# Cross attention with an FFN on one core: maxima turned before negation, a head's six chunks added in one reduction, contexts split in the first stage

### What is the reference?

```python
# B, SQ, SK, D, H = 8, 224, 750, 512, 16
xn = layernorm(x)
q, k, v = proj(xn, wq, bq), proj(ctx, wk, bk), proj(ctx, wv, bv)     # 16 heads of 32
scores = einsum('bhqd,bhkd->bhqk', q, k) / sqrt(32)
probs  = softmax(scores, axis=-1)
x = x + einsum('bhqk,bhkd->bhqd', probs, v).reshape(B, SQ, D) @ wo.T + bo
y = layernorm(x)
h = silu(fp4_linear(y, w_gate)) * fp4_linear(y, w_up)    # both operands quantised in blocks of 16
x = x + fp4_linear(h, w_down)
```

### What was edited?

Maxima: TensorE turns `mx` itself (8 rows). ScalarE reads the bank with scale -1 into `row_hi`, VectorE then makes `row_lo` from the same bank and `row_hi`; two DMAs send them. The two VectorE negations go. Sums: VectorE adds a head's six chunks with one reduction over a strided view instead of three additions; it takes the last two heads of group 1 (before: the last one), and in each unit it takes one early maximum ahead of the last head's sum. Contexts: the fourth chunk of each context's low part goes from VectorE to GpSimd; the first context is split in `prepare`; the low parts of the key and value weights go from VectorE to GpSimd. For that, `kstack` is two tensors, half of its rows of ones are written in `attend`, and the waits for the stores of queries move from the end of `prepare` into `attend`.

```diff
@@ prepare, sync: at its end
-            sp.wait_ge(item_stored, 16)
-            sp.wait_ge(first_ctx_loaded, 16)
-            sp.wait_ge(q_stored[0], 32 * (B // 2))
-            sp.wait_ge(q_stored[1], 32 * (B // 2 - 1) + 32 * G)
@@ prepare, gpsimd
-            for g in range(G):
+            for g in range(G // 2):
                 for h in range(HG):
                     wait(pool, stack_ready, g * HG + h)
-                    pool.memset(kstack[96:STACK, g, h, :].bitcast(F32), 1.0).then_inc(stack_ready, 1)
-            pool.wait_ge(stack_ready, G * HG)
+                    pool.memset(early_kstack[96:STACK, g, h, :].bitcast(F32), 1.0).then_inc(stack_ready, 1)
+            pool.wait_ge(stack_ready, G // 2 * HG)
+
+            def weights_lo(n):
+                k, c = divmod(n, KC)
+                pool.wait_ge(w_hi_ready, n + 1)
+                nc.gpsimd.tensor_tensor((wk_lo, wv_lo)[k][:, c, :], wraw_kv[:, k, c],
+                                        (wk_hi, wv_hi)[k][:, c, :].bitcast(F32), ALU.subtract)
+
+            for n in range(KC + 2):
+                weights_lo(n)
             quant.ratios(pool, 0, 0, wt[:, :], 512)
+            for n in range(KC + 2, 2 * KC):
+                weights_lo(n)
             quant.values(pool, 0, 0, wt[:, :], 512)
+            for c in (0, 2):
+                pool.wait_ge(ctx_hi_ready, c + 1)
+                nc.gpsimd.tensor_tensor(ctx_lo[:, c, :], ctx_raw[:, c, :], ctx_hi[:, c, :].bitcast(F32),
+                                        ALU.subtract).then_inc(ctx_lo_ready, 1)
@@ prepare, scalar
+                if b == B - 2:
+                    act.wait_ge(first_ctx_loaded, 16)
+                    for c in range(KC):
+                        nc.scalar.activation(ctx_hi[:, c, :], ctx_raw[:, c, :], ACT.Copy
+                                             ).then_inc(ctx_hi_ready, 1)
@@ prepare, vector
-                if b < 4:
-                    weights_lo(b)
...
+            for c in (1, 3):
+                dve.wait_ge(ctx_hi_ready, c + 1)
+                nc.vector.tensor_tensor(ctx_lo[:, c, :], ctx_raw[:, c, :], ctx_hi[:, c, :].bitcast(F32),
+                                        ALU.subtract).then_inc(ctx_lo_dve, 2)
@@ attend
-        POOL_HEADS, DVE_HEADS = (HG, 3, 3, 3), (0, 1, 1, 1)
+        POOL_HEADS, DVE_HEADS = (HG, 2, 3, 3), (0, 2, 1, 1)
@@ attend, sync
             load_items(0)
+            sp.wait_ge(q_stored[0], 32 * (B // 2))
+            sp.wait_ge(q_stored[1], 32 * (B // 2 - 1) + 32 * G)
@@ attend, gpsimd
-                for c in (0, 2) if isinstance(b, int) and b == 0 else range(KC - 1):
+                for c in range(KC):
...
-            split_ctx(0)
+            pool.wait_ge(q_stored[0], 32 * (B // 2))
+            pool.wait_ge(q_stored[1], 32 * (B // 2 - 1) + 32 * G)
+            pool.wait_ge(item_stored, 16)
+            for g in range(G // 2):
+                for h in range(HG):
+                    wait(pool, ones_ready, g * HG + h)
+                    pool.memset(late_kstack[96:STACK, g, h, :].bitcast(F32), 1.0).then_inc(ones_ready, 1)
@@ attend, scalar
-                nc.scalar.activation(mrow[:, :], max_turned, ACT.Copy).then_inc(mrow_ready, 1)
-
-            split_ctx(0)
+                nc.scalar.activation(row_hi[:, :], max_turned, ACT.Copy, scale=-1.0).then_inc(row_hi_ready, 1)
@@ attend, vector
-            def head_sums(b, g, h, part):
...
-            def negate(V):
...
+            def head_sums(b, g, h):
+
+                dve.wait_ge(pv_done, b * G + g)
+                dve.wait_ge(probs_ready, b * (G * PAIRS) + (PAIRS * g + HALF * h + HALF))
+                nc.vector.reduce_sum(half_sum[:, h, 0:SQ], probs[:, h, :].rearrange("p (c q) -> p q c", q=SQ),
+                                     AX.X).then_inc(dve_sums_ready, 1)
+
+            def row_rest(V):
+
+                dve.wait_ge(row_hi_ready, V + 1)
+                nc.vector.scalar_tensor_tensor(out=row_lo[:, :], in0=max_turned, scalar=-1.0,
+                                               in1=row_hi[:, :].bitcast(F32), op0=ALU.mult,
+                                               op1=ALU.subtract).then_inc(mrow_ready, 1)
...
-                        elif op == "scores" and g > 0 and at == [HG - 1, 1]:
-                            head_sums(b, g, HG - 1, 0)
+                        elif op == "turn":
+                            row_rest(b * G + (g + 1))
+                        elif op == "head" and POOL_HEADS[g] <= at[0] < HG - 1:
+                            head_sums(b, g, at[0])
...
+                    if has_early(g, last):
+                        early_maxima(b * G + (g + 2), range(1))
                     if g > 0:
-                        head_sums(b, g, HG - 1, 1)
+                        head_sums(b, g, HG - 1)
                     if has_early(g, last):
-                        early_maxima(b * G + (g + 2), range(EARLY))
-                    if g == 0 and not last:
-                        split_ctx_end(b + 1)
+                        early_maxima(b * G + (g + 2), range(1, EARLY))
@@ attend, tensor
             def turn_maxima(V):
-                pe.wait_ge(neg_ready, V + 1)
+                pe.wait_ge(max_ready, V * (2 * HG) + 2 * HG)
 
                 wait(pe, mrow_ready, V)
-                nc.tensor.transpose(max_turned, neg[:, :], identity[0:QT, 0:QT]
+                nc.tensor.transpose(max_turned, mx[:, :], identity[0:QT, 0:QT]
                                     ).then_inc(mT_done, 1)
```

More of the change, by code:

```diff
@@ L182, in make_identity, with prepare @@
                        base=0, pattern=[[-1, P]], channel_multiplier=1).then_inc(ready, 1)
-def prepare(nc, x, wqT, bq, wkT, wvT, w_items, wk_hi, wk_lo, wv_hi, wv_lo, q_s, w_s, kstack, qstack,
-            ctxT, ctx_raw):
+def prepare(nc, x, wqT, bq, wkT, wvT, w_items, wk_hi, wk_lo, wv_hi, wv_lo, q_s, w_s, early_kstack,
+            ctxT, ctx_raw, ctx_hi, ctx_lo, ctx_hi_ready, ctx_lo_ready, ctx_lo_dve, q_stored, item_stored):
     with ExitStack() as ctx:
@@ L199, in prepare @@
         X_SLOTS = 3
-        wraw = sb("wraw", [P, 3, KC, D])
+        qst_hi, qst_lo = sb("qst_hi", [P, 2, G, SQ], F32R), sb("qst_lo", [P, 2, G, SQ], F32R)
+        w_T = sb("w_T0", [P, KC, P])
+        wraw_kv, wraw_q = sb("wraw_kv", [P, 2, KC, D]), sb("wraw_q", [P, KC, D])
         wq_hi, wq_lo = sb("wq_hi", [P, KC, D], F32R), sb("wq_lo", [P, KC, D], F32R)
@@ L206, in prepare @@
         xT_hi, xT_lo = sb("xT_hi", [P, 2, KC, SQ], F32R), sb("xT_lo", [P, 2, KC, SQ], F32R)
-        qst_hi, qst_lo = sb("qst_hi", [P, 2, G, SQ], F32R), sb("qst_lo", [P, 2, G, SQ], F32R)
         identity, eps = sb("identity0", [P, P]), sb("eps0", [QT, 1])
-        wt, w_T = sb("wt0", [P, 512]), sb("w_T0", [P, KC, P])
+        wt = sb("wt0", [P, 512])
         quant = Quantiser(nc, sb, sem, "w0", 512, 1)
@@ L225, in prepare @@
         q_done, q_hi_ready, q_lo_ready = sem("q_done"), sem("q_hi_ready"), sem("q_lo_ready")
-        q_stored = [sem("q_stored0"), sem("q_stored1")]
-        item_loaded, item_T, item_copied, item_stored = (sem("item_loaded0"), sem("item_T0"),
-                                                         sem("item_copied0"), sem("item_stored0"))
+        item_loaded, item_T, item_copied = sem("item_loaded0"), sem("item_T0"), sem("item_copied0")
         first_ctx_loaded = sem("first_ctx_loaded")
@@ L242, in _ @@
             for c in range(KC):
-                sp.dma_start(wraw[:, 0, c], wqT[c * P:(c + 1) * P, :]).then_inc(wq_loaded[c], 16)
+                sp.dma_start(wraw_q[:, c], wqT[c * P:(c + 1) * P, :]).then_inc(wq_loaded[c], 16)
             sp.dma_start(bq_sb[:, :], bq).then_inc(bq_loaded, 16)
@@ L247, in _ @@
             for k, w in ((1, wkT), (2, wvT)):
-                sp.dma_start(wraw[:, k], w.rearrange("(c p) n -> p c n", p=P)).then_inc(w_loaded[k], 16)
+                sp.dma_start(wraw_kv[:, k - 1], w.rearrange("(c p) n -> p c n", p=P)).then_inc(w_loaded[k], 16)
             sp.dma_start(wt[:, :], w_items[0]).then_inc(item_loaded, 16)
@@ L304, in weights_hi @@
                     act.wait_ge(w_loaded[k + 1], 16)
-                    nc.scalar.activation((wk_hi, wv_hi)[k][:, c, :], wraw[:, k + 1, c], ACT.Copy
+                    nc.scalar.activation((wk_hi, wv_hi)[k][:, c, :], wraw_kv[:, k, c], ACT.Copy
                                          ).then_inc(w_hi_ready, 1)
@@ L311, in _ @@
                 act.wait_ge(wq_loaded[c], 16)
-                nc.scalar.activation(wq_hi[:, c], wraw[:, 0, c], ACT.Copy).then_inc(wq_hi_ready, 1)
+                nc.scalar.activation(wq_hi[:, c], wraw_q[:, c], ACT.Copy).then_inc(wq_hi_ready, 1)
             x_hi(0)
@@ L366, in x_lo @@
                         xT_hi[:, b % 2, :, s].bitcast(F32), ALU.subtract).then_inc(xT_lo_ready, 1)
[L368 to L373, removed]
             norm(0)
@@ L377, in _ @@
                 dve.wait_ge(wq_hi_ready, c + 1)
-                nc.vector.tensor_tensor(wq_lo[:, c], wraw[:, 0, c], wq_hi[:, c].bitcast(F32),
```

(111 more changed lines are left out.)

4 lines of the change are left out of this document (removed).

### What did one profiled run look like?

The page is one execution under the profiler, slowest core; times in us unless marked ns, Lnnn a source line. Parts: engine busy times, 40 slices in busy tenths (PEclk is TensorE's granted clock), DMA queues, the critical chain, the costliest instruction groups (busy, mean ns, idle before and its releaser), DMA issues. The chain is left out here.

```text
span 1131.5 us, 21124 instructions
## 1 busy us (share of the span) xinstructions
PE 1045.3 (92%) x7004; PEld 874.3 (77%) x7004; DVE 799.3 (71%) x1215; ACT 515.9 (46%) x964; POOL 550.6 (49%) x452
## 2 busy tenths in 40 slices
PE   5977999999999999999999998387999999999996
PEld 5876888778778787787787866276888888888885
DVE  6946688677787886877878865588666666666643
ACT  3432554654645546546455445544333333333321
POOL 4010765864756658647566567244333333333311
PEclk9988999999999999999999997599999999999998
DMA  8666265364453652634536336610212122111000
GB/s 275 194 181 148 74 180 150 81 168 112 128 159 101 175 152 76 170 112 126 162 100 175 100 96 208 218 56 29 66 57 68 64 65 73 56 56 56 28 19 28
DMA packets 93213, 128.48 MB, mean 114 GB/s; under 512 B 13680, under 2 KB 52976, under 8 KB 93168
## 3 DMA queue, kind: packets, MB, share of 16 engines
q1 hardware_dynamic: 93168, 127.90, 39.2%
HBM read 63.53 MB, written 27.23 MB: 80 GB/s over the span
## 5 line engine op out<-in xcount | busy, mean ns | idle before, releaser
L920 DVE TENSOR_REDUCE mx<-max_banks 112x1 f32<-112x752 f32 x256 | 231.3, 933 | 77.4 <-PE max_banks L1027 77.0
L858 ACT ACTIVATE probs<-score_bank 125x448 f32<-125x448 f32 x384 | 202.9, 541 | 95.9 <-PE score_bank L1048 92.2
L1027 PE MATMUL max_banks<-kstack,qstack 96*112 96x376 f32 x512 | 137.5, 360 | 20.4 <-DVE mx L920 10.8
L1048 PE MATMUL score_bank<-qstack,kstack 98*125 98x224 f32 x768 | 152.3, 287 | 3.0 <-DMA qstack<-mrow 1.4
L1048 PEld LDWEIGHTS score_bank<-qstack,kstack 98*125 98x125 f32 x768 | 131.9, 191 | 22.5 <-ACT probs L858 7.0
L95 PE MATMUL gu_banks<-w_hi,yT_hi 128*128 128x512 f32 (+1 forms) x336 | 126.2, 376 | 2.5 <-DVE raw_buf L1525 2.5
L97 PE MATMUL gu_banks<-w_hi,yT_lo 128*128 128x512 f32 (+1 forms) x336 | 124.7, 371 | 0.0
L769 POOL TENSOR_TENSOR half_sum<-probs 125x448 f32<-125x448 f32 x72 | 83.7, 1162 | 77.3 <-ACT probs L858 77.3
L1027 PEld LDWEIGHTS max_banks<-kstack,qstack 96*112 96x112 f32 x512 | 77.8, 180 | 51.9 <-DVE mx L920 24.4
L147 POOL TENSOR_TENSOR code_h<-raw_buf,ninv_h 128x1408 f32<-128x1408 f32 x14 | 37.8, 2698 | 127.2 <-DVE ninv_h L139 127.2
L95 PE MATMUL side_bank<-ctx_hi,early_w 128*128 128x376 f32 (+1 forms) x256 | 88.4, 345 | 6.9 <-POOL ctx_lo L754 6.8
(11 more groups left out here) (135 smaller groups left out, 2396.7 us busy)
## 6 DMA issues: line engine op xcount, KB each, us to landing
kstack<-kT_hi SPq DMA_DIRECT2D x256, 93.8 KB, 2.2
raw_buf<-ctxT SPq DMA_DIRECT2D x8, 1500.0 KB, 7.0
kstack<-kT_lo SPq DMA_DIRECT2D x128, 93.8 KB, 2.2
qstack<-q_s SPq DMA_DIRECT2D x96, 112.0 KB, 2.3
w_s<-w_T SPq DMA_DIRECT2D x33, 256.0 KB, 2.2
wt<-w_items SPq DMA_DIRECT2D x8, 1024.0 KB, 5.6
early_w<-w_s SPq DMA_DIRECT2D x4, 1024.0 KB, 7.8
late_lo<-w_s SPq DMA_DIRECT2D x5, 768.0 KB, 7.2
```

Of the source, the lines that this page charges most:

```text
L858: nc.scalar.activation(probs[:, h, 2 * cp * SQ:2 * (cp + 1) * SQ], score_banks[(HALF * h + cp) % 2][0:CH, 0:2 * SQ], ACT.Exp, scale=SCORE_ ...
L920: nc.vector.reduce_max(mx[:, 2 * h + t:2 * h + t + 1], max_banks[0:QT, t, :, 0:KH], AX.XY).then_inc(max_ready, 1)
L1027: last = nc.tensor.matmul(max_banks[0:QT, t, s, 0:KH], qstack[0:96, g, h, t * QT:(t + 1) * QT], kstack[0:96, g, h, k0:k0 + KH], start=True ...
L1048: last = nc.tensor.matmul(score_banks[(HALF * h + cp) % 2][0:CH, k * SQ:(k + 1) * SQ], kstack[0:STACK, g, h, c * CH:(c + 1) * CH], qstack[ ...
```

### How fast was the old version?

| what | value |
|---|---|
| time, median of 3 runs | 1131.69 us (1131.43 to 1133.52) |
| the profiled execution | 1133.28 us, span 1131.5 us |
| TensorE matmul busy | 1045.3 us (92%) |
| VectorE busy | 799.3 us (71%) |
| ScalarE busy | 515.9 us (46%) |
| GpSimd busy | 550.6 us (49%) |
| mean granted TensorE clock | 0.973 |
| maxima matmuls (L1027) | 137.5 us busy, 20.4 us idle before them, 10.8 of it until VectorE's maxima |

### What happened to the run time?

Change in run time: +1.4%.

The changed kernel takes 1148.26 us (median of 4 runs, 1145.86 to 1149.51) against 1132.45 us before (4 runs): ratio 1.0137, 95% interval 1.0117 to 1.0157. It is slower; the forecast was 1121.7 us, faster.

A forecast was written before the change was run, and what follows sets the result against it. The prediction took TensorE as the bound in attention, idling mostly in short waits for VectorE, plus one long gap at the start. Terms -5 -9 +4 +1 -1 = -10 us gave 1121.7 us, between 1110 and 1131.

The forecast's parts named there:

- strongest opposite case: Reduction with stride 224 takes about twice 1.55 us; sums matmuls of 24 units wait 1 us more; about 1143 us; slower 0.13.
- The early maximum, 9 us off: Attention: first early maximum runs ahead of the head's sums, so TensorE's third and next early tiles wait less; 9 us off.
- The row's longer way, 4 us on: Attention: turned row passes ScalarE, then VectorE, before its bank is free; about 0.3 us in most units, 4 us back.
- The start, 5 us off: Start: earlier context split and no query-store wait let projection start near 72, sparing some slow matmuls; about 5 us off.
- 1 us for the first stage: First stage: relieved of VectorE work but with GpSimd contending, it gains 1 us.
- The fourth context chunk on GpSimd: Attention: GpSimd's fourth context chunk lands about 0.3 us late in seven batches; 1 us added, with rounding down.
- VectorE, 40 us less busy: Single reductions, dropped negations and a moved context chunk cut VectorE time by some 40 us, little of it on the path.

### Why was the prediction wrong?

**Main cause.** The kernel became slower because the new reduction reads elements that lie far apart, and takes 2.5 us for it. The prediction said that VectorE adds a head's six chunks in one reduction of about 1.55 us, scaled from a contiguous reduction of 512 elements in 0.68 us. It reads elements that lie 224 apart and takes 2.52 us. With that view made contiguous and nothing else changed (the same shapes, though other sums), the same instruction takes 1.53 us and the kernel 1127.35 us instead of 1148.26 us: the distance between the elements costs 20.9 us (19.1 us by the two kernels' ratios to the kernel before), more than the whole slowdown of 15.8 us. The size estimate from a contiguous row was right to 0.02 us; what failed was to carry it over to a strided view as the likeliest case.

The prediction did name the slow strided read as its strongest opposite case: the reduction takes twice 1.55 us, the matmuls that add a head's sums over partitions wait 1 us more in each of 24 units, and the time is about 1143 us. The cause and the direction came true, the working did not. The reduction took 1.6 times 1.55 us; those matmuls waited 7.6 us for VectorE in all (1.0 us before); the larger waits, 23.9 us, stood where the case had none, at the bank of the turned row. Its terms do not give its time either: 24 us of waits, and the 9 us of gain lost again, on top of 1121.7 us make 1154.7 us. That 1143 us lies near the measured time is luck.

By that rule each element of the view, 896 bytes from the last, is a new line. The traces agree in direction, and give the size for this reduction: 2500 against 1530 ns for 1344 elements, 0.72 ns more per element. Distances between 4 and 896 bytes were not tried, so the runs do not show that the line is what counts.

**How 1 us per reduction becomes 21 us.** The instruction stands twice on TensorE's path. At a unit's end its result is the last input of the matmuls that add a head's sums over partitions (the sums matmuls). In group 1 a second reduction in mid-unit stands in VectorE's queue ahead of the key split and of the low part of the turned row; the row's bank is then released late, and TensorE stands still for 1.63 us instead of the 0.8 us that it stands with the contiguous read too. With that head's sum back on GpSimd the kernel took 1137.19 us, so the mid-unit reduction accounts for 11.1 us and the unit ends for the rest, about 10 us (1137.19 against 1127.35, a comparison across two kernels that also differ in GpSimd's share and ran on different chips). From TensorE's wait for the last V piece of the first batch to that of the last batch lie seven batches; they took 549.4 us in the changed kernel, 538.6 us with that head back, 529.1 us with the contiguous read and 529.8 us before, which splits the loss in the same way. Of what is left at the unit ends, waits of the sums matmuls make up 6.1 us (6.3 against 0.2 us); where the remaining 3 to 4 us stand was not found.

**Part of it is the clock.** After the long stand in group 1 the granted clock fell to 0.50, the lower of the two levels (1.2 GHz), in four of the eight batches (those at 221, 378, 535 and 614 us). Window, TensorE busy, loads, VectorE, ScalarE, GpSimd, then the clock:

```profile
377.00:378.00 1.00, 0.89 (x6) 0.47 (x10) 1.00 (x3) 0.00 (x0) 0.00 (x0) 0.74 0.00 0
378.00:379.00 1.00, 1.00 (x16) 0.56 (x12) 1.00 (x1) 0.00 (x0) 0.00 (x0) 0.50 0.02 4
379.00:380.00 1.00, 1.00 (x20) 0.47 (x16) 1.00 (x1) 0.00 (x0) 0.00 (x0) 0.50 0.25 58
380.00:381.00 1.00, 1.00 (x18) 0.56 (x14) 1.00 (x2) 0.00 (x0) 0.00 (x0) 0.55 0.61 138
381.00:382.00 1.00, 1.00 (x24) 0.48 (x16) 0.14 (x1) 0.00 (x0) 0.00 (x0) 1.00 0.77 180
```

```profile
377.71 4.02 PE L1153 MATMUL side_bank<-probs,v_sb 125*32 125x224 f32 x48
...
456.57 2.48 PE L1153 MATMUL side_bank<-probs,v_sb 125*32 125x224 f32 x48
```

The 48 products took 4.02 us, nearly all of it at the low clock, and 2.48 us at the high one. That batch's stretch from group 1's wait to group 2's was 16.6 us (377.11 to 393.72), the next batch's 15.6 us (456.04 to 471.60): 1.05 us more, about 4 us in all. TensorE's busy time in the seven batches (window, its length, busy time, granted clock, then DMA), before and after, says the same:

```profile
132.35:662.14 529.79, 512.07 (x4117) 1.00 0.48 131
```

```profile
125.31:674.71 549.40, 515.93 (x4117) 0.99 0.46 127
```

It grew by 3.9 us of the 19.6 us. With the contiguous read and with the head back on GpSimd no such fall was seen before the last batch, where the kernel before shows the low clock too.

**The early maximum, 9 us off: true in the wait, not in the sum.** The prediction had TensorE wait less for VectorE's maxima. It did: 8.0 us of matmul waits fell to 1.5 us (1.3 us with the contiguous read). But seven middle batches took 529.8 us before and 529.1 us with the contiguous read: the waits for the turned row, 17.3 us with that read, took the place. The 9 us and the 4 us set against them were to leave 5 us; they left 0.7 us. The figure of 9 us was a quarter of 35.2 us of idle time that counted weight loads, a choice without a row behind it; the plain matmul waits for maxima summed to 8.0 us in attention and, by the page before, to 10.8 us in the whole run, so that 9 us would have been nearly all of them.

**The row's longer way, 4 us on: larger as a wait, small in the time, not the cause.** The prediction added 0.3 us in most units to 17 waits for ScalarE's copy, 7.4 us, read from a list that counts weight loads; the matmuls themselves had waited for it once, 0.2 us. Now they waited for the row's low part in 22 units, 0.8 us each with the contiguous read, 17.3 us in all. Little of it shows in the time, since other waits went. With the negation restored and the reduction kept the kernel still took 1145.49 us, 2.8 us less than the changed one. With the additions restored, the kernel took 1128.64 us with the new row and 1127.72 us with the old: within their scatter (1126.4 to 1131.2, 1125.7 to 1129.0).

**The start, 5 us off and 1 us for the first stage: right.** Splitting the context in the first stage gained 7.0 us up to the wait for the last V piece of the first batch (132.35 to 125.31 us). With the turned row and the sums both put back as before, the kernel took 1127.72 us, 5 us or 0.53% (0.38 to 0.68%) under the kernel before. The fourth context chunk on GpSimd was put at 1 us, though its terms, 0.3 us in seven batches, give 2.1 us. In the kernel with the row and the sums put back TensorE waited 9.5 us for GpSimd's sums (1.6 us before), 2.3 and 1.7 us of it in the first and the last batch and 0.9 us in each between; whether the chunk is the reason was not tried by itself.

**VectorE, 40 us less busy: not that much.** Its busy time fell by 22.6 us (799.3 to 776.7), since the reductions took 80.5 us where about 50 had been counted. With the contiguous read it fell by 53.0 us (to 746.3), so the 40 us themselves were too low: the two negations alone had taken 16.2 and 11.9 us. That little of this work was on the path came true: with 53.0 us less of it the seven batches were 0.7 us shorter. Less work on an engine did not help when the work left was one long piece in front of a short one that TensorE waits for.

### What carries over to other kernels?

Cost a reduction by its read pattern as well as by its element count: look in the trace for one with the same distance between elements, and where none is found, let the slow case carry a real chance. Before merging several short instructions into a long one, list what stands behind it in that engine's queue and who waits for it; here the short instruction behind it, 0.24 us long, was the one that released a bank. And when a wait disappears, check the length of the repeated stretch and not the table of waits: the next wait may take its place to the microsecond.

### What did the hardware show that was not expected?

A reduction over 1344 fp32 values per partition takes 1.53 us when six neighbours make a group and 2.50 us when they lie 896 bytes apart; 224 short groups cost nothing that shows, since 1408 contiguous values in 88 groups take 1.61 us in the feed-forward stage:

```profile
L131 DVE TENSOR_REDUCE bmax_h<-raw_buf x14: 1561/1609/1620, 755.8 to 1104.6; 128x88 f32<-128x1408 f32 x14
```

The strided reduction takes nearly the same time whether GpSimd adds beside it or not (2.59 us at 452.73, with GpSimd adding until 454.31; 2.50 us at 456.76, with GpSimd idle; 2442 to 2589 ns over 32 executions).

VectorE's two-input additions are another matter. With the three additions put back, the last one of a head took 0.39 us in each of the 14 times that no GpSimd addition ran beside it, and 0.72 to 1.21 us in the other 10:

```profile
448.00 0.93 POOL L786 TENSOR_TENSOR half_sum<-half_sum 125x224 f32<-125x224 f32 x1
448.43 0.74 DVE L942 TENSOR_TENSOR half_sum<-half_sum 125x224 f32<-125x224 f32 x1
...
463.31 0.39 DVE L942 TENSOR_TENSOR half_sum<-half_sum 125x224 f32<-125x224 f32 x1
```

A stand of 1.6 us in a stream that is otherwise full was followed by the low clock in some batches and by the full clock in others (1.63 us each at 377.11 and at 456.04). With the negation restored, where TensorE stood still for 1.6 to 2.1 us in group 1, the low clock followed in four of the eight batches as well. What decides it was not tried.
